# Steps of two feed-forwards and an attention on one core re-timed: probability products in two bursts, zeros written by ScalarE, bulk transfers later, layer norms started before their transposes

## The chip, the cores and the metric

The kernel runs on one core of one Trainium2 chip. The metric is the device time of one execution in microseconds (us). The engines are PE (TensorE: matmuls and transposes; PEld is its weight load), DVE (VectorE), ACT (ScalarE), POOL (GpSimd) and SP (SyncE, which here only issues DMAs). Each engine runs its own list of instructions in order, and semaphores tie the lists together.

## What is computed

Six blocks act in turn on `x` of shape (4, 512, 128), float32. Each first normalizes its input over the last axis (`_layernorm`).

```python
x = x + 0.5 * _L0_ffn_ref(_layernorm(x), ...)   # f0: 16 experts, top 4, plus a shared expert
x = x + _L0_attn_ref(_layernorm(x), ...)        # at: causal attention, 16 heads of 8
x = x + 0.5 * _L0_ffn_ref(_layernorm(x), ...)   # f1: the same weights as f0
x = x + 0.5 * _L1_ffn_ref(_layernorm(x), ...)   # m0: 8 experts, top 1, 256 rows each
x = x + _L1_attn_ref(_layernorm(x), ...)        # rg: gated linear recurrence
x = x + 0.5 * _L1_ffn_ref(_layernorm(x), ...)   # m1
# L0_ffn: hg, hu = x@Wg, x@Wu;  act = silu(hg)*hu;  y = sum_e cw[e] * act[e]@Wd[e] + shared;  returns x + y
# L0_attn: softmax(q k^T / sqrt(8) + causal mask) v, then the output projection
```

## The kernel before

**Tiling.** Tokens lie in four batches of 512 (four tiles of 128). In f0 and f1 a step is one chunk of 128 hidden units of one batch: chunk 0 of a batch is the shared expert, chunks 1 to 8 hold two experts each. So a feed-forward has 36 steps, nine for each batch. A step has these parts:

- `up` (PE, L1141 to L1143): six 128x512 matmuls, three each for gate and up, since every operand is split into a high and a low part (`xh`, `xl`, `wuh`, `wul`). They fill one of two pairs of PSUM banks (`GU`).
- `silu` (ACT, L625), then `mul` (DVE, L874), which reads the bank pair and writes a product buffer (`slot_of`). `up` of step n may start when `mul` of step n-2 is done.
- `weigh` (POOL, L525): the product times the experts' weights per token, which come by DMA into `cwb` (six buffers in `xf` and `cwb_own`); chunk 0 has none.
- `dn` (PE, L1216): the down matmuls of the step, into the sum of its batch. `add_y` (DVE, L879) adds a batch's sum to `xs`.

The products of f0 have nine buffers, those of f1 three.

**Beside the steps.** `front(key, i, st, b, steps)` puts named operations of a batch beside step numbers, and each engine's program walks the steps and does its share of what `beside` holds. The names are:

- `S`: statistics of the layer norm (DVE, L771 to L778), then the power on POOL (L510). `A`: the norm applied (DVE, L785, four tiles, into `xn`). `T`: the four transposes (PE, L1159), the high part copied by ACT (L608), the low part by DVE (L798), and in f0 and f1 half of `xn` added to `xs` (L793).
- `R`: the router's logits (PE, 12 small matmuls) and their sigmoid (ACT, L618). `r0` to `r4`: the choice of the experts (DVE, some 30 small instructions, the last L862). `W`: the weights transposed (PE, L1183) and copied (ACT, L649); SP writes them to `cw_rows` (L438) and reads them back spread over partitions (L444).
- In f1, for the block m0: `S`, `A`, `T`, `R1`, `m1`, `C`, `m2`, `m3` (its norm and router) and `D` (POOL's scatter of rows into `disp`).
- In f0 and at: `Q`, `K`, `V` (projections), `M` (the transposed row maxima), `OT`, `FT`, `PO` (the way out of the attention).

**The attention** runs 160 units (four batches, four groups of heads, ten pairs of a key tile and a query tile). Step i does `P1` of unit i (scores for the row maximum, L1256, with a mask matmul L1259 on the diagonal; DVE takes the maximum, L887), `P2` of unit i-17 (scores again, L1272; ACT takes the exponential, L634) and, for the group of unit i-20, `PV` for key tile k when the last unit of that k has come up (L1287: 128x32 stationary, 8 records). `P1` and `P2` share six PSUM banks in turn.

**Before the first step.** `arena_f` and `arena_r` hold weights first and the spread heads later; three of their quarters must be zero. In the kernel before, SP copies a zero tile into them by three DMAs of 2048 KB (L391). POOL waits for them at step 20 of f0, SP before it loads the first scores. SP also fills the two scatter targets `disp` with a constant (L396, 1056 KB each).

**Order.** Nothing is chosen at run time: these tables fix the order of every engine, and SP's program is its own list of waits and DMAs.

## Time and profile before

| what | value |
|---|---|
| median of 3 runs (lowest to highest) | 625.67 us (623.42 to 630.95) |
| the profiled execution, its span | 625.73 us, 624.0 us |
| busy: PE, PEld, DVE, ACT, POOL | 534.6, 381.5, 413.8, 250.0, 219.1 us |
| granted TensorE clock, mean of the core | 0.94 |

The span runs from the first to the last instruction in the profile; the time has some 1.7 us more around it. "Busy" of PE counts each matmul from its start to its modelled end, and neighbours overlap. The granted clock is 1.00 at 2.4 GHz and 0.50 at 1.2 GHz; a value between is a mean over a stretch that had both. In rows of the timeline the brackets at the end give the engine's idle time before the instruction and what ended it.

### The profile page before, as it was taken

How to read it: one execution, taken by the hardware profiler on the slowest of the kernel's cores; microseconds unless marked ns; L12 is line 12 of the kernel's file. 1: busy time of each engine (PE TensorE's matmuls, PEld its weight loads, DVE VectorE, ACT ScalarE, POOL GpSimd, SP SyncE). 2: the span in 40 equal slices, each digit the busy share in tenths (PEclk: the TensorE clock that was granted, in tenths of full speed). 3: DMA queues.
4: the chain of work that ended last, by engine and by line, in shares of the span. 5: the costliest groups of instructions: out<-in, count | busy, mean ns of one | idle time of the engine just before them, and what ended most of it. 6: DMA issues, size and time to landing. Idle time of an engine off the chain costs nothing. (4 is left out here: it accounts for less than half of the span.)

```text
span 624.0 us, 9616 instructions
## 1 busy us (share of the span) xinstructions
PE 534.6 (86%) x3287; PEld 381.5 (61%) x3287; DVE 413.8 (66%) x1239; ACT 250.0 (40%) x439; POOL 219.1 (35%) x239
## 2 busy tenths in 40 slices
PE   5765999987999998999998987898898996767893
PEld 3655987864455555545546876777648944355693
DVE  4649768349787786587734887975638636784481
ACT  4341242313665563666685235442213207320130
POOL 2007445331232221122233434537441631327144
PEclk9987999988999997999999999999989999775997
DMA  8983131623434224112417132213012130111200
GB/s 288 384 229 109 65 122 52 210 71 97 133 101 154 77 78 152 51 54 84 145 31 302 47 109 87 86 45 128 17 50 61 37 88 1 34 35 54 77 28 31
DMA packets 45328, 62.46 MB, mean 100 GB/s; under 512 B 5890, under 2 KB 22816, under 8 KB 45024
## 3 DMA queue, kind: packets, MB, share of 16 engines
q1 hardware_dynamic: 43232, 58.02, 29.4%
q0 software_dynamic: 2048, 3.83, 1.8%
q8 instruction: 26, 0.43, 0.3%
q14 instruction: 22, 0.18, 0.1%
HBM read 40.77 MB, written 15.07 MB: 89 GB/s over the span
## 5 line engine op out<-in xcount | busy, mean ns | idle before, releaser
L887 DVE TENSOR_REDUCE tile_max<-ps 128x4 f32<-128x512 f32 x160 | 104.3, 685 | 36.1 <-PE ps L1259 19.1
L625 ACT ACTIVATE sil<-ps 128x512 f32<-128x512 f32 x72 | 43.0, 597 | 93.2 <-PE ps L1143 93.2
L1256 PE MATMUL ps<-arena_r,qrow 128*128 128x512 f32 x160 | 71.8, 462 | 1.6 <-DVE xs L879 1.1
L634 ACT ACTIVATE arena_f<-ps 128x512 f32<-128x512 f32 x112 | 62.4, 598 | 25.8 <-PE ps L1272 25.6
L1272 PE MATMUL ps<-arena_r,krow 128*128 128x512 f32 x160 | 71.8, 457 | 0.8 <-issue 0.5
L1403 PE MATMUL ps<-maskb,identb 128*128 128x512 bf16 x247 | 62.6, 415 | 6.6 <-ACT mgb L600 5.2
L1141 PE MATMUL ps<-xh,wuh 128*128 128x512 f32 x144 | 64.4, 447 | 2.0 <-DVE act L874 1.9
L1216 PEld LDWEIGHTS ps<-wds,act 128*128 128x128 f32 x384 | 52.0, 200 | 11.8 <-POOL act L525 7.7
L1216 PE MATMUL ps<-wds,act 128*128 128x128 f32 x384 | 53.0, 284 | 7.1 <-POOL act L525 7.1
L1143 PE MATMUL ps<-xl,wuh 128*128 128x512 f32 x144 | 58.9, 409 | 0.0
L1142 PE MATMUL ps<-xh,wul 128*128 128x512 f32 x144 | 58.8, 408 | 0.0
L510 POOL TENSOR_TENSOR xs<-veps,mhalf 128x4 f32<-128x4 f32 x24 | 24.9, 1037 | 93.4 <-DVE veps L778 92.7
L525 POOL TENSOR_TENSOR act<-act,xf 128x512 f32<-128x512 f32 x28 | 36.5, 1305 | 51.7 <-DVE act L874 51.7
L533 POOL TENSOR_SCALAR_AFFINE_SELECT arena_f<-arena_f 128x512 f32<-128x512 f32 x32 | 20.4, 637 | 94.2 <-ACT arena_f L634 94.2
L874 DVE TENSOR_TENSOR act<-sil,ps 128x512 f32<-128x512 f32 x48 | 32.8, 684 | 30.4 <-ACT sil L625 29.8
L1256 PEld LDWEIGHTS ps<-arena_r,qrow 128*128 128x128 f32 x160 | 31.8, 200 | 34.4 <-DVE tile_max L887 22.5
L608 ACT CAST xh<-ps 128x512 fp32r<-128x512 f32 x24 | 14.1, 587 | 90.6 <-PE ps L1159 90.4
L1403 PEld LDWEIGHTS ps<-maskb,identb 128*128 128x128 bf16 x247 | 25.6, 105 | 38.9 <-issue 9.3
L1159 PE MATMUL ps<-cst,xn 128*128 128x128 f32 x96 | 17.4, 310 | 32.0 <-DVE xn L785 30.0
L785 DVE TENSOR_SCALAR xn<-xs 128x128 f32<-128x128 f32 x96 | 37.4, 474 | 4.5 <-POOL xs L510 4.5
L541 POOL DMA_INDIRECT disp<-xs,idx_s x32 | 31.9, 997 | 12.6 <-issue 7.2
L1272 PEld LDWEIGHTS ps<-arena_r,krow 128*128 128x128 f32 x160 | 30.9, 196 | 8.4 <-issue 3.4
(201 smaller groups left out, 1141.1 us busy)
## 6 DMA issues: line engine op xcount, KB each, us to landing
xf<-cw_rows SPq DMA_DIRECT2D x44, 256.0 KB, 3.9
cwb_own<-cw_rows SPq DMA_DIRECT2D x20, 256.0 KB, 3.8
arena_r<-qrow SPq DMA_DIRECT2D x2, 2048.0 KB, 17.7
arena_f<-in_w SPq DMA_DIRECT2D x2, 2048.0 KB, 10.1
qrow<-q_rows SPq DMA_DIRECT2D x16, 192.0 KB
arena_r<-k_rows SPq DMA_DIRECT2D x64, 48.0 KB
krow<-k_rows SPq DMA_DIRECT2D x16, 192.0 KB
arena_r<-q_rows SPq DMA_DIRECT2D x64, 48.0 KB
```

What stands on the lines that cost most here:

```text
L525: pool.tensor_tensor(a, a, cwb[m % CW_BUFS], ALU.mult).then_inc(cw_done, 1)
L625: sc.activation(sil[:, n % 2, :], GU[n % 2][:, 0, :], ACT.Silu).then_inc(silu_done, 1)
L634: sc.activation(pt[k][:, :, P * (t - k):P * (t - k) + P], src, ACT.Exp, scale=DH ** -0.5).then_inc(exp_done, 1)
L785: ins = v.tensor_scalar(tile(st, b, j), x[:, 0:P], x[:, R_MEAN:R_RSTD], x[:, R_RSTD:ROW], ALU.subtract, ALU.mult)
L887: v.tensor_reduce(tile_max[g % 2][:, t, k, :], src, X, ALU.max).then_inc(max_done, 1)
L1141: pe.matmul(dst, ah, bh, start=start, stop=False)
L1142: pe.matmul(dst, al, bh, start=False, stop=False)
L1143: return pe.matmul(dst, ah, bl, start=False, stop=stop)
L1216: ins = pe.matmul(YF[b % 2][:, P * j:P * j + P], slot_of(s, i)[:, P * j:P * j + P], wds[:, (k - 1) % NK, :], start=(k == 0 and j == 0), st ...
L1256: ins = pe.matmul(dst, qrow[g % 2][:, P * q:P * q + P], kz[g % 2][:, :, P * k:P * k + P], start=True, stop=(k < q))
L1272: pe.matmul(dst, krow[g % 2][:, P * k:P * k + P], qz[g % 2][:, :, P * t:P * t + P], start=True, stop=True).then_inc(p2_done, 1)
L1403: pe.matmul(SL[0], identb[:, :], maskb[:, :].unsqueeze(1).broadcast_to([P, 4, P]), start=True, stop=True)
```

## The change

- `PV` comes in two bursts for a group of heads: key tiles 0 and 1 together, later 2 and 3 together.
- The zeros are written by ACT, in twelve copies of 128x1024 from a zero tile, one beside each of the first twelve steps of f0. POOL waits for the first four before it sets the ones in `va`.
- The DMAs of `vec` and `b2s` and the two of `disp` move down SP's list: behind the weights of the second and of the third batch of f0.
- The tables: `S` and `A` stand further ahead of `T` in both feed-forwards; `S` and `A` of the second batch of the attention stand in f0; the router, `weigh` and `dn` come some steps later.
- f1 has five product buffers, and its `mul` waits for `dn` five steps back.
- In f0, `mul` of steps 4 to 8 stands behind what is beside the step, no longer ahead of it.

```diff
--- before.py
+++ after.py
@@ -233,52 +233,61 @@
-        L0_FRONT = [(-1, "S"), (0, "A"), (1, "T"), (2, "R"), (3, "r0"), (4, "r1"), (5, "r2"), (5, "r3"), (6, "r4"),
-                    (7, "W")]
-        L0_SECOND = [(4, "S"), (5, "A"), (6, "T"), (7, "R"), (7, "r0"), (8, "r1"), (8, "r2"), (9, "r3"), (9, "r4"),
-                     (10, "W")]
+        L0_SECOND = [(3, "S"), (4, "A"), (6, "T"), (8, "R"), (8, "r0"), (9, "r1"), (9, "r2"), (10, "r3"), (11, "r4"),
+                     (13, "W")]
+        L0_LATER = [(-4, "S"), (-3, "A"), (1, "T"), (3, "R"), (4, "r0"), (5, "r1"), (5, "r2"), (6, "r3"), (6, "r4"),
+                    (8, "W")]
+        L1_LATER = [(-4, "S"), (-3, "A"), (2, "T"), (4, "R"), (5, "r0"), (5, "r1"), (6, "r2"), (6, "r3"), (7, "r4"),
+                    (8, "W")]
         L1_FRONT = [(0, "S"), (2, "A"), (3, "T"), (4, "R1"), (5, "m1"), (6, "C"), (7, "m2"), (7, "m3")]
         front("pre", 0, ST_F0, 0, [(0, "S"), (2, "A"), (3, "T"), (5, "R"),
                                    (6, "r0"), (7, "r1"), (8, "r2"), (9, "r3"), (10, "r4")])
         put("f0", 6, "W", ST_F0, 0)
         front("f0", 0, ST_F0, 1, L0_SECOND)
         for b in range(2, B):
-            front("f0", NK * (b - 1), ST_F0, b, L0_FRONT)
+            front("f0", NK * (b - 1), ST_F0, b, L0_LATER)
 
 
         for i in range(-40, NU + V_LAG + 20):
-            for name, every, shift, count in (("S", UN * HG, -38, B), ("A", UN * HG, -35, B), ("T", UN * HG, -32, B),
+            for name, every, shift, count in (("S", UN * HG, -40, B), ("A", UN * HG, -37, B), ("T", UN * HG, -32, B),
                                               ("Q", UN * HG, -30, B), ("K", UN * HG, -23, B), ("V", UN * HG, -21, B),
                                               ("M", UN, UN + 2, NG), ("OT", UN, V_LAG + 15, NG),
                                               ("FT", UN * HG, V_LAG + 48, B), ("PO", UN * HG, V_LAG + 50, B)):
                 n, rest = divmod(i - shift, every)
+                if name in ("S", "A") and n == 1:
+                    continue
                 if rest == 0 and 0 <= n < count:
                     if i < 0:
                         put("f0", NF + 2 + i // 3, name, ST_AT, n)
                     elif i < len(STEPS):
                         put("at", i, name, ST_AT, n)
                     else:
-                        put("f1", (i - len(STEPS)) // 2, name, ST_AT, n)
+                        put("f1", {"OT": 0, "FT": 1, "PO": 3}[name], name, ST_AT, n)
+        front("f0", 24, ST_AT, 1, [(0, "S"), (2, "A")])
         front("at", NU - 60, ST_F1, 0, [(-6, "S"), (-3, "A"), (-2, "T"), (8, "R"), (9, "r0"), (10, "r1"), (11, "r2"), (13, "r3"),
                                         (15, "r4"), (18, "W")])
 
         def weighs_at(s, i):
-            if s or i >= 14:
-                return [i] if i < NF else []
-            return {0: [0], 8: [1, 2], 9: [3, 4], 10: [5, 6], 11: [7, 8], 12: [9, 10, 11], 13: [12, 13]}.get(i, [])
+            if s:
+                return [i - 1] if 1 <= i <= NF else []
+            first = {0: [0], 9: [1], 10: [2, 3], 11: [4, 5], 12: [6, 7], 13: [8, 9], 15: [10, 11], 16: [12, 13], 17: [14, 15],
+                     18: [16, 17], 20: [18], NF: [NF - 2, NF - 1]}
+            return first.get(i, [i - 2] if 21 <= i < NF else [])
 
         def downs_at(s, i):
-            if s or i >= 15:
-                return [i - 2] if i >= 2 else []
-            return {2: [0], 9: [1, 2], 10: [3, 4], 11: [5, 6], 12: [7, 8], 13: [9, 10], 14: [11, 12]}.get(i, [])
+            if s:
+                return [i - 3] if 3 <= i < NF + 1 else [NF - 2, NF - 1] if i == NF + 1 else []
+            first = {2: [0], 10: [1, 2], 11: [3, 4], 12: [5, 6], 13: [7], 14: [8], 16: [9, 10], 17: [11, 12], 18: [13, 14],
+                     19: [15, 16], 20: [17], NF: [NF - 4, NF - 3], NF + 1: [NF - 2, NF - 1]}
+            return first.get(i, [i - 4] if 22 <= i < NF else [])
 
         for b in range(1, B):
-            front("f1", NK * (b - 1) + (b == 1), ST_F1, b, L0_FRONT)
+            front("f1", NK * (b - 1), ST_F1, b, L1_LATER if b > 1 else
+                  [(0, "S"), (1, "A"), (2, "T"), (4, "R"), (5, "r0"), (6, "r1"), (6, "r2"), (7, "r3"), (7, "r4"), (9, "W")])
         for b in range(B - 1):
-            front("f1", NK * b + 11, ST_M0, b, [(0, "S"), (1, "A"), (2, "T"), (3, "R1"), (4, "m1"), (5, "C"),
-                                                (5, "m2"), (6, "m3")])
+            front("f1", NK * b + 12, ST_M0, b, [(0, "S"), (1, "A"), (3, "T"), (4, "R1"), (5, "m1"), (6, "C"), (6, "m2"), (7, "m3")])
             for j in range(TB):
-                put(*(("f1", NK * b + 19 + j) if b < B - 2 else ("m0", 1)), "D", ST_M0, TB * b + j)
+                put(*(("f1", NK * b + 21 + j) if b < B - 2 else ("m0", 1)), "D", ST_M0, TB * b + j)
         front("m0", 0, ST_M0, B - 1, L1_FRONT)
         for j in range(TB):
             put("m0", 7, "D", ST_M0, NT - TB + j)
@@ -329,8 +338,10 @@
...
@@ -329,8 +338,10 @@
                         slots.append(("P2", i - P_LAG))
                         plan_pe.append(("P2", 0, i - P_LAG))
                     g, n = divmod(i - V_LAG, UN)
-                    if i >= V_LAG and n in K_LAST:
-                        plan_pe.append(("PV", 0, TB * g + K_LAST.index(n)))
+                    if i >= V_LAG and n in K_LAST[1::2]:
+                        k = K_LAST.index(n)
+                        plan_pe.append(("PV", 0, TB * g + k - 1))
+                        plan_pe.append(("PV", 0, TB * g + k))
             if key in ("m0", "m1"):
                 for e in range(-1, E1 + 1):
                     if e + 1 < E1:
...
@@ -345,6 +356,7 @@
+        ZEROS = 12
@@ -359,7 +371,7 @@
         def slot_of(s, i):
-            return ring0[i % 9] if s == 0 else act[:, (NF + i) % 3, :]
+            return ring0[i % 9] if s == 0 else (ring0[0:3] + ring0[7:9])[i % 5]
                 sp.dma_start(stage[:, first:end], wup[:, first:end]).then_inc(in_wup[n], 16)
-            sp.dma_start(vec[:, :], vecs).then_inc(in_v, 16)
             sp.dma_start(wds[:, :, :], wdn).then_inc(in_p, 16)
             sp.dma_start(xs[:, TB:NT, 0:P], xv[:, TB:NT, :]).then_inc(in_xr, 16)
-            sp.dma_start(b2s[:, :, :], b2.partition_broadcast(P)).then_inc(in_v, 16)
-            sp.wait_ge(qrow_zero, 1)
-            nothing = qrow[0][:, :].bitcast(F32).unsqueeze(1).broadcast_to([P, 8, S])
-            for dst in (arena_f[:, 4096:8192], arena_r[:, 0:4096].bitcast(F32), arena_r[:, 4096:8192].bitcast(F32)):
-                sp.dma_start(dst.rearrange("p (n s) -> p n s", s=S), nothing).then_inc(arena_zero, 16)
             sp.wait_ge(w_lo, 3)
             sp.dma_start(stage[:, 0:PJ_N], proj).then_inc(in_w, 16)
-            sp.wait_ge(empty_set, 1)
-            for m in range(2):
-                sp.dma_start(disp[m].rearrange("(t p) d -> p t d", p=P),
-                             empty[:, :].unsqueeze(1).broadcast_to([P, NT, ROW])).then_inc(zeroed, 16)
 
             def rows_out(b):
                 for n, name in enumerate("QK"):
@@ -446,12 +448,19 @@
 
             for b in range(B - 1):
                 weights_in(0, b, range(1, NK))
+                if b == 1:
+                    sp.dma_start(vec[:, :], vecs).then_inc(in_v, 16)
+                    sp.dma_start(b2s[:, :, :], b2.partition_broadcast(P)).then_inc(in_v, 16)
+            sp.wait_ge(empty_set, 1)
+            for m in range(2):
+                sp.dma_start(disp[m].rearrange("(t p) d -> p t d", p=P),
+                             empty[:, :].unsqueeze(1).broadcast_to([P, NT, ROW])).then_inc(zeroed, 16)
             weights_in(0, B - 1, range(1, 7))
             rows_out(0)
             weights_in(0, B - 1, range(7, NK))
             sp.wait_ge(krow_zero, 2)
             sp.wait_ge(presets, PRESETS)
-            sp.wait_ge(arena_zero, 48)
+            sp.wait_ge(arena_zero, ZEROS)
             first_scores_in(0)
             second_scores_in(0)
             for g in range(NG):
...
+
+            def zero(n):
+                if n == 0:
+                    sc.wait_ge(qrow_zero, 1)
+                dst = (arena_f[:, 4096:8192], arena_r[:, 0:4096], arena_r[:, 4096:8192])[n // 4]
+                c = slice(1024 * (n % 4), 1024 * (n % 4) + 1024)
+                sc.copy(dst[:, c].rearrange("p (n s) -> p n s", s=S),
+                        qrow[0][:, :].bitcast(F32).unsqueeze(1).broadcast_to([P, 2, S])).then_inc(arena_zero, 1)
 
             def exp_unit(j):
                 g, n = divmod(j, UN)
...
+                    if key == "f0" and i < ZEROS:
+                        zero(i)
...
             def mul(s, i):
                 n = NF * s + i
                 v.wait_ge(silu_done, n + 1)
-                if s and i < 3:
+                if s and i < 5:
                     v.wait_ge(dn_done, NF)
                 elif s:
-                    v.wait_ge(dn_done, n - 2)
+                    v.wait_ge(dn_done, n - 4)
                 elif n >= 9:
                     v.wait_ge(dn_done, n - 8)
                 v.tensor_tensor(slot_of(s, i), sil[:, n % 2, :], GU[n % 2][:, 1, :], ALU.mult).then_inc(mul_done, 1)
...
                 for i in range(count):
                     if key == "at" and i < NU:
                         max_unit(i)
-                    if key == "f0" and 4 <= i < NK:
-                        mul(0, i)
                     besides(key, i)
                     if key == "f0" and i == NK:
                         half_in(ST_F0, 0)
-                        magnitude()
                         v.wait_ge(krow_zero, 2)
                         for n in range(2):
                             v.memset(krow[n][MAX_ROW:MAX_ROW + 1, :].bitcast(F32), 1.0).then_inc(krow_one, 1)
+                    if key == "f0" and i == 22:
+                        magnitude()
                     if key == "f0" and i == 11:
                         split_lo(pjl[:, :], stage[:, 0:PJ_N], pjh[:, :], 4)
...
-                        if i < NF and (key == "f1" or i >= NK):
+                        if i < NF and (key == "f1" or i >= 4):
```

How the lists of two engines differ at three places (names without buffer numbers; `ps` is PSUM).

DVE in f0 before, from the end of the first batch's router (`cwx`) through the norm of the second batch (`stats`, `xs`, `veps`, `xn`); `pair<-sil,ps` is a `mul`:

```order
L862 SCALAR_TENSOR_TENSOR cwx<-rank,tsum 128x4x16
L874 TENSOR_TENSOR pair<-sil,ps 128x512
L771 BN_STATS stats<-xs 128x6 x4
L774 BN_AGGR xs<-stats 128x2 x4
L778 TENSOR_SCALAR veps<-xs 128x4
L874 TENSOR_TENSOR pair<-sil,ps 128x512
L785 TENSOR_SCALAR xn<-xs 128x128 x4
L874 TENSOR_TENSOR pair<-sil,ps 128x512
L798 TENSOR_TENSOR xl<-ps,xh 128x512
```

The same place now:

```order
L881 SCALAR_TENSOR_TENSOR cwx<-rank,tsum 128x4x16
L790 BN_STATS stats<-xs 128x6 x4
L793 BN_AGGR xs<-stats 128x2 x4
L797 TENSOR_SCALAR veps<-xs 128x4
L804 TENSOR_SCALAR xn<-xs 128x128 x4
L893 TENSOR_TENSOR pair<-sil,ps 128x512
L790 BN_STATS stats<-xs 128x6 x4
L793 BN_AGGR xs<-stats 128x2 x4
L797 TENSOR_SCALAR veps<-xs 128x4
L893 TENSOR_TENSOR pair<-sil,ps 128x512
L817 TENSOR_TENSOR xl<-ps,xh 128x512
```

The norm of the second batch stands ahead of one `mul`, and the statistics of the third batch have come in behind it.

PE in the attention before, from the product of key tile 0 (32x512) to that of key tile 1 (32x384); `krow` is `P2`, `qrow` is `P1`, `cst,pair` the transposes of `OT`:

```order
L1287 MATMUL ps<-arena_f 32x512 x4
L1256 MATMUL ps<-arena_r,qrow 128x512
L1272 MATMUL ps<-arena_r,krow 128x512
L1256 MATMUL ps<-arena_r,qrow 128x512
L1259 MATMUL ps<-maskb,identb 128x512
L1295 MATMUL ps<-cst,pair 128x128 x4
L1272 MATMUL ps<-arena_r,krow 128x512
L1256 MATMUL ps<-arena_r,qrow 128x512
L1272 MATMUL ps<-arena_r,krow 128x512
L1287 MATMUL ps<-arena_f 32x384 x4
L1256 MATMUL ps<-arena_r,qrow 128x512
```

The same group now:

```order
L1313 MATMUL ps<-cst,pair 128x128 x4
L1290 MATMUL ps<-arena_r,krow 128x512
L1274 MATMUL ps<-arena_r,qrow 128x512
L1290 MATMUL ps<-arena_r,krow 128x512
L1305 MATMUL ps<-arena_f 32x512 x4
L1305 MATMUL ps<-arena_f 32x384 x4
L1274 MATMUL ps<-arena_r,qrow 128x512
```

The two products stand side by side, three steps later than the first one stood.

DVE in f0 before, the end of the fourth batch's router (`rank`, `tsum`, `cwx`) and the statistics for the first batch of the attention:

```order
L874 TENSOR_TENSOR pair<-sil,ps 128x512
L853 SCALAR_TENSOR_TENSOR rank<-left,sig 128x64
L855 TENSOR_REDUCE tsum<-rank 128x4
L856 TENSOR_SCALAR tsum<-tsum 128x4
L857 RECIPROCAL tsum<-tsum 128x4
L862 SCALAR_TENSOR_TENSOR cwx<-rank,tsum 128x4x16
L874 TENSOR_TENSOR pair<-sil,ps 128x512
L771 BN_STATS stats<-xs 128x6 x4
L774 BN_AGGR xs<-stats 128x2 x4
L778 TENSOR_SCALAR veps<-xs 128x4
```

The same place now (`left` is the router's part before):

```order
L940 MATCH_REPLACE left<-best,msk 128x20 x4
L872 SCALAR_TENSOR_TENSOR rank<-left,sig 128x64
L874 TENSOR_REDUCE tsum<-rank 128x4
L875 TENSOR_SCALAR tsum<-tsum 128x4
L876 RECIPROCAL tsum<-tsum 128x4
L881 SCALAR_TENSOR_TENSOR cwx<-rank,tsum 128x4x16
L790 BN_STATS stats<-xs 128x6 x4
L793 BN_AGGR xs<-stats 128x2 x4
L797 TENSOR_SCALAR veps<-xs 128x4
L790 BN_STATS stats<-xs 128x6 x4
L793 BN_AGGR xs<-stats 128x2 x4
L797 TENSOR_SCALAR veps<-xs 128x4
```

Behind the router's end stands no longer a `mul` and one set of statistics, but two sets, for the first two batches of the attention, with no `mul` between.

## Rows read from the trace of the kernel before

**Rows 1.** Windows by stage: stretch and its us, busy us and instructions, clock, DMA share, GB/s
```profile
27.60:136.30 108.70, 90.21 (x544) 79.15 (x543) 68.63 (x199) 33.53 (x52) 46.10 (x38) 0.94 0.44 135
136.30:151.60 15.30, 11.30 (x37) 6.67 (x37) 13.62 (x32) 3.27 (x6) 1.01 (x1) 0.78 0.10 31
151.60:328.60 177.00, 169.33 (x1064) 89.49 (x1065) 126.47 (x286) 108.60 (x208) 43.64 (x67) 0.97 0.33 99
328.60:447.60 119.00, 103.44 (x666) 90.01 (x667) 86.07 (x269) 49.25 (x70) 55.56 (x46) 0.99 0.31 106
```

**Rows 2.** Groups of PE that idled, 27.6 to 62.9 us: busy, mean ns, idle before, releasers
```profile
L1216 PE MATMUL ps<-wds,act 128*128 128x128 f32 x16 | 3.8, 431 | 6.0 <-POOL act L525 6.0
L1141 PE MATMUL ps<-wuh,xh 128*128 128x16 f32 x8 | 2.2, 272 | 3.5 <-DVE xl L798 3.5
L1159 PE MATMUL ps<-cst,xn 128*128 128x128 f32 x8 | 1.7, 354 | 4.9 <-DVE xn L785 4.9
```

**Rows 3.** The same view, 62.9 to 136.3 us, the first of four such groups
```profile
L1216 PE MATMUL ps<-wds,xd 128*128 128x128 f32 x64 | 8.4, 276 | 1.0 <-POOL xd L525 1.0
```

**Rows 4.** Timeline of PE in f0: start, us, instruction
```profile
30.87 1.09 PE L1159 MATMUL ps<-cst,xn 128*128 128x128 f32 x4 [3.25 <-DVE xn L785]
...
50.00 3.79 PE L1216 MATMUL ps<-wds,act 128*128 128x128 f32 x16 [6.03 <-POOL act L525]
```

**Rows 5.** Timeline of DVE in f0
```profile
27.00 0.86 DVE L771 BATCH_NORM_STATS2 stats<-xs 128x6 f32<-128x128 f32 x4
...
29.61 1.11 DVE L785 TENSOR_SCALAR xn<-xs 128x128 f32<-128x128 f32 x4 [0.55 <-POOL xs L510]
...
51.17 4.97 DVE L785 TENSOR_SCALAR xn<-xs 128x128 f32<-128x128 f32 x4
```

**Rows 6.** Timeline of POOL in f0
```profile
28.56 1.02 POOL L510 TENSOR_TENSOR xs<-veps,mhalf 128x4 f32<-128x4 f32 x1 [19.59 <-DVE veps L778]
47.71 1.01 POOL L510 TENSOR_TENSOR xs<-veps,mhalf 128x4 f32<-128x4 f32 x1 [18.14 <-DVE veps L778]
48.69 2.48 POOL L525 TENSOR_TENSOR act<-act,xf 128x512 f32<-128x512 f32 x2
```

**Rows 7.** Timeline of SP: the DMAs it issues, us of issuing
```profile
21.81 9.98 SPq L396 DMA_DIRECT2D disp<-empty  x2
31.83 3.70 SPq L438 DMA_DIRECT2D cw_rows<-cwt  x1
39.98 2.50 SPq L444 DMA_DIRECT2D xf<-cw_rows  x4
```

**Rows 8.** Table of DMA issues: how many, KB each, median us to landing
```profile
cw_rows<-cwt SPq DMA_DIRECT2D x8, 32.0 KB, 1.6
```

**Rows 9.** Timeline of PE, first steps of the attention
```profile
143.81 1.09 PE L1159 MATMUL ps<-cst,xn 128*128 128x128 f32 x4 [2.92 <-DVE xn L785]
```

**Rows 10.** Timeline of PE around products (L1287) inside and at the attention's end
```profile
191.78 0.85 PE L1287 MATMUL ps<-arena_f 128*32 128x384 f32 x8
192.57 0.51 PE L1256 MATMUL ps<-arena_r,qrow 128*128 128x512 f32 x1
192.91 0.39 PE L1141 MATMUL ps<-xh,pjh 128*128 128x512 f32 x1
193.14 0.39 PE L1142 MATMUL ps<-xh,pjl 128*128 128x512 f32 x1
...
326.87 0.85 PE L1287 MATMUL ps<-arena_f 128*32 128x384 f32 x8
327.54 0.61 PE L1287 MATMUL ps<-pt_b,arena_f 128*32 128x256 f32 x8
```

**Rows 11.** Groups of PE in f1, 328.6 to 447.6 us: the transposes
```profile
L1159 PE MATMUL ps<-cst,xn 128*128 128x128 f32 x24 | 3.8, 281 | 10.3 <-DVE xn L785 8.2 <-DVE pair L941 2.0
```

**Rows 12.** Window of the densest stretch of f1, columns as in the first group
```profile
364.00:390.40 26.40, 19.94 (x125) 16.77 (x124) 21.29 (x75) 9.78 (x14) 10.86 (x10) 1.00 0.23 72
```

**Rows 13.** Timeline of ACT: a copy of the zeros' size
```profile
11.32 1.05 ACT L595 CAST wuh<-arena_f 128x1024 fp32r<-128x1024 f32 x1
```

2 lines of the change are left out of this document (1 added, 1 removed).

## The prediction

> **What bounds the kernel now.** I read the windows by stage first. In both feed-forwards and in the attention PE has the most busy time: 90.2 of 108.7 us in the rest of f0, 169.3 of 177.0 in the attention, 103.4 of 119.0 in f1 [rows 1]. The stretch of 15.3 us at the attention's start is different: DVE is busy for 13.6 of it, PE for 11.3, at a mean granted clock of 0.78. So PE is the bound, and what can be won is its idle time, the time that it runs at the lower clock, and its own work. The groups of PE with the idle time before them come next, because they name who ended each wait. In f0 up to 62.9 us they add to 14.4 us (6.0 for POOL's weighed products, 3.5 for the low parts, 4.9 for a norm [rows 2]), then to some 4.0 us in four groups of 1.0 to 1.1 [rows 3]; in f1 the transposes alone wait 10.3 us [rows 11]. The stages behind f1 are the same in both programs, and I leave them out of the sum.
>
> **f0, first half.** PE waits 3.25 us for the norm of the second batch, then transposes at the lower clock: 1.09 us for the four, against 0.63 at 2.4 GHz in the later ones (24 take 3.8 us [rows 11]). The chain ahead is DVE's statistics from 27.00, POOL's power from 28.56 to 29.58, DVE's norm from 29.61 [rows 4 to 6]. The new list drops one `mul` from ahead of the statistics, which starts them some 0.6 us earlier; the chain of 3.7 us stays, and `mul` of step 4, which PE's next `up` needs, now stands behind it. I take a gain of 0.6 us, and PE still idles some 2.6 us and comes back at 1.2 GHz, as before. The wait for the low part (most of the 3.5 us [rows 2]) is replaced by waits for `mul` behind the norm of the third batch; gain 0.5.
>
> The large wait is 6.03 us before 50.00 [rows 4]. It has two causes, and both go. POOL makes the power for the third batch from 47.71, and the first weighed product starts only behind it, at 48.69 [rows 6]; the power waited for statistics that stand behind the router on DVE. In the new list they stand some steps ahead. And the weights came late: SP issued the two large `disp` writes from 21.81 to 31.79, only then the small write of the weights, whose data were back for reading at 39.98, 8.2 us after; the median of eight such writes is 1.6 us [rows 7, 8]. Without the zeros and `disp` ahead, the write goes out once ACT has copied the weights, before 31.83, and its loads 2 us on; PE needs the first product at 43.97 (50.00 less 6.03), or a little earlier now. So 6.0 us go. With them goes the stretch at 1.2 GHz behind the wait: 16 down matmuls took 3.79 us there, where 64 take 8.4 later, 2.1 for 16 [rows 3, 4]: 1.7, and some 0.5 for the transposes behind; and the two waits before 62 us, 1.67 and 1.47 (the rest of the 4.9 and of the 3.5 [rows 2]). Sum 0.6 + 0.5 + 6.0 + 2.2 + 3.1 = 12.4.
>
> Against it: POOL now weighs from 34 us on without a pause, and the third batch's norm comes there. The same four instructions took 1.11 us at 29.61 and 4.97 us at 51.17, beside POOL's products [rows 5, 6]. So I take 2 us off: 10.4. The Trainium skill ("SBUF — State Buffer", section "Who interferes with whom") says that DVE and POOL lock one port pair for whole instructions; the rows [rows 5] agree. By that rule each norm moved beside `weigh` costs DVE up to 3.9 us, as here; with all six such norms at that price some 8 us of the gain would be lost.
>
> **f0, second half.** The four waits (4.0 us) go where a norm or the `W` transposes ended them. But DVE gets pile-ups: with two `up` ahead at most, PE stalls when DVE puts more than about 1 us beyond PE's step between two `mul`. A set of statistics costs 1.5 us (27.00 to 28.56 [rows 5, 6]), a norm 1.1 to 2. The third batch's router now has the next statistics and the next norm inside it, and the fourth's ends with two sets of statistics, 3 us in a row. A steady step of PE takes 2.3 us (an `up` of 1.4 and a `dn` of 0.9). I estimate new stalls of 2.7 and 2 us, against 3 to 4 that go, and one late `mul` more: net -1.5 (a loss). **f0: 10.4 - 1.5 = 8.9**, with bounds 4 (no more than the 6.0 wait, less the 2) and 16.5 (all idle time of [rows 2, 3] and the 2.2, less the 2.6 of the first gap and the end's 1.1).
>
> **The zeros on ACT.** Twelve copies of 1.05 us [rows 13] are 12.6 us on an engine that is busy for 33.5 of 108.7 us [rows 1]. They lie between a `silu` and the next; ACT then has 1.65 us a step against PE's 1.4 to 2.3. I count nothing; if the cover fails in steps 8 and 9, where two table loads stand too, 1 us.
>
> **Late transfers.** SP issues the two `disp` writes when the third batch's loads are out, some ten us before the fourth's weights are ready. They took 10.0 us to issue in a full queue [rows 7], less in an empty one. The fourth batch's weights are needed four steps after their write, 9 us, and take about 6. So 0, bounds 0 and 4. The Trainium skill ("DMA: Bandwidth & Descriptors", section "Queues, rings and completion order") has each DMA engine take a queue's descriptors in ring order, so that a small write waits for bulk ahead of it; [rows 7, 8] show such a wait, 8.2 us against 1.6. By that rule this place could cost what the first batch lost, if the writes still ran when the fourth weights come.
>
> **The attention's start.** PE waits 2.92 us for a norm and restarts at 1.2 GHz [rows 9]. DVE sets the pace there (13.6 of 15.3 us [rows 1]): ten maxima, statistics, norm. Statistics and norm, 1.5 + 1.1, leave this stretch for f0. I take 2.5, bounds 1 and 3.5. The wait for the norm of f1's first batch (part of a later clock dip) stays: its table entry is unchanged.
>
> **The bursts.** A product between other matmuls costs more than its columns. From the second product to the next matmul are 0.79 us (192.57 less 191.78), from that one to the next 0.34, and only then the usual 0.23 (193.14 less 192.91). At the end of the attention, with no scores left, two products do stand side by side, and from one to the other are 0.67 us (327.54 less 326.87) [rows 10]. So a product that another follows saves 0.12 + 0.11, and its own entry costs some 0.09 less (an estimate, by the 0.11): some 0.3 us. Two of four in each of 16 groups: 32 x 0.3 = 9.6 us, if PE is the bound throughout. It isn't quite: DVE has 126.5 us of 177 and ACT 108.6 [rows 1], unevenly, and through a burst of 1.9 us (0.85 for the second product, some 1.06 for the longer first) they get nothing but what the six banks hold. I take **7**, bounds 0 and 9.6.
>
> **f1.** The transposes' waits are 8.2 us for norms and 2.0 at the start [rows 11]. The start changes kind: `OT` now comes before the first `up`, and waits for ACT's copy of the last sums (0.9 us), and the first norm's chain is as long as it was: 0. In the middle DVE is the limit: 21.3 us busy of 26.4 [rows 12], in many short instructions with a gap behind each, some 24 in all. So of the 6.5 us that PE idles there 1 to 2 can go, and of the 7 elsewhere (15.6 in all [rows 1], less 6.5 and 2.0) about 5; the routers of early batches are packed tighter (new stall, 2). The five buffers and the later `dn` free POOL's place in the chain, whose last wait is 1.1 us at the very end, and hide what is left. **f1: 5**, bounds -1 and 9.
>
> **The sum.** 8.9 + 2.5 + 7 + 5 = 23.4. Against the profiled execution: span 624.0 - 23.4 = 600.6, plus 1.7 around it, 602.3; that execution (625.73) stands at the median (625.67). Forecast **602 us**, own range 594 to 610.
>
> **Rivals.**
> - DVE takes over. Its work is the same and is only packed differently; in f1's middle it has hardly any slack, and in f0 the moved norms meet `weigh`. Then f0 gives 5, f1 0, the bursts 3 and the start 2.5: 10.5, 615 us. For it speak the 4.97 us of [rows 5] and the busy share of [rows 12]; against it that DVE as a whole has 69 of 109 us in f0.
> - The waits go nearly all, and the clock with them: 16.5 + 3.5 + 9.6 + 8 = 37.6, 588 us. For it: most PE waits are for single late norms; against it the first gap, whose chain stays.
> - The bursts don't do what they say, since a product after a product waits for its own semaphores as any other: 7 less, 609 us.
> - Slower than before. In each group of the attention ACT and DVE stand still through a burst, and PE then waits for their banks. A group takes 11.1 us now and needs 7.9 of DVE (177.0 and 126.5 over 16 [rows 1]); with both bursts idle (3.0) DVE is at 10.9. The other gains (16.4) are lost when a group takes 1.0 us longer than now. If the refill of the banks costs 1.7 more, as when ACT's and DVE's extra copies also fall behind the bursts, a group takes 12.6: 24 - 16.4 = 7.6 slower, 633 us. Against it: DVE has three maxima in the banks at a burst's begin, 2 us of work.
>
> **How the numbers follow.** Forecast 0.50, DVE takes over 0.22, nearly all waits go 0.16, bursts give nothing 0.09, slower 0.03. The range leaves out a part of the two ends: 588 to 617. A measurement of this kernel can tell about 2%, 12.5 us. Below 613 lie the forecast, the case of 588, that of 609 and some of 615: 0.80. Within 2%: 0.17. Slower: 0.03.
>
> **What the new profile would show.** PE's row before the first batch's weighed products has no wait of 6 us, and the small write of the weights lands in 2 us. The first transposes of the second batch still wait 2 to 3 us. PE shows new waits for DVE's `mul` behind the third and fourth routers of f0. Two products follow each other at 0.67 to 0.9 us 32 times, and the stretch from the first `P2` to the last product is 165 to 172 us. ACT's copies show 1.0 us. Transposes in f1 wait under 4 us. The forecast is wrong if DVE's moved norms take 5 us each, if PE's loads wait for `tile_max` behind each burst, or if the clock falls in places where it held.

## The result, and the profile after

The changed kernel took 618.32 us (median of 4 runs, 616.24 to 620.68), the kernel before 626.93 us in the runs beside it: a ratio of 0.9859, 95% interval 0.9811 to 0.9907. That is 1.4% faster: clear of the noise, and less than 2%. I had forecast 602 us with a range of 588 to 617, so the time lies outside it. The profiled execution after took 617.93 us, with a span of 616.2.

I cut both spans at the same work (stretches are those of one profiled execution each): the first `dn` matmul, the first `P1`, the first `P2`, the end of the last product and the end of f1's last `dn`. The first `dn` comes at 21.61 us before and at 20.90 after (19.1 to 21.8 in all runs, as the first loads arrive). I leave this prelude out of f0 from here on.

| stretch, us | forecast | before | after | difference |
|---|---|---|---|---|
| f0, first `dn` to first `P1` | -8.9 | 114.7 | 114.5 | -0.2 |
| start of the attention, to first `P2` | -2.5 | 15.3 | 12.8 | -2.5 |
| products, to the last one | -7 | 177.4 | 167.9 | -9.5 |
| f1, to its last `dn` | -5 | 118.5 | 124.4 | +5.9 |

Ahead of these four stretches after is 0.7 us shorter, and behind them 0.7 us again.

Windows of after by these stages; columns as in [rows 1], to which they answer:
```profile
20.90:135.38 114.48, 96.48 (x574) 83.50 (x572) 76.42 (x235) 43.89 (x65) 46.07 (x39) 0.96 0.41 123
135.38:148.18 12.80, 10.21 (x37) 6.05 (x37) 11.21 (x20) 3.17 (x6) 0.00 (x0) 0.87 0.12 38
148.18:316.06 167.88, 157.57 (x1070) 91.29 (x1070) 123.09 (x277) 106.98 (x208) 43.62 (x67) 0.99 0.34 105
316.06:440.45 124.39, 106.30 (x657) 93.38 (x658) 92.53 (x278) 49.35 (x70) 56.41 (x46) 0.95 0.29 101
```

f0 and f1 of before at the same cuts:
```profile
21.61:136.29 114.68, 96.07 (x573) 83.65 (x572) 73.05 (x222) 35.70 (x55) 46.10 (x38) 0.94 0.47 149
329.01:447.52 118.51, 102.95 (x658) 89.77 (x658) 86.07 (x269) 49.25 (x70) 55.19 (x46) 0.99 0.31 106
```
The attention gained more than I said, f1 lost, and f0 stands still. DVE's busy time in f1 rose from 86.1 to 92.5 us. One set of statistics (nine small instructions, some 1.5 us) has moved from the attention's end into it; the rest of the work is the same, and its six norms alone take 17.1 us in place of 11.1. That is the first clue. PE's time shows a second: of the 5.9 us, 2.5 are idle time (18.1 us against 15.6), and 3.4 are busy time for the same matmuls. The granted clock was 0.50 for 13.7 us of f1 in after (367.6 to 374.4 and 401.7 to 408.6), and for 3.4 us in before.

**f0.** The waits of PE, from its timeline in after (L1159 is now the first of an `up`, L1177 `T`, L893 `mul`, L804 the norm); they answer to [rows 2 to 4]:
```profile
29.57 1.00 PE L1177 MATMUL ps<-cst,xn 128*128 128x128 f32 x4 [2.64 <-DVE xn L804]
39.85 0.76 PE L1159 MATMUL ps<-xh,wuh 128*128 128x512 f32 x1 [4.04 <-DVE pair L893]
49.73 0.50 PE L1159 MATMUL ps<-xh,wuh 128*128 128x512 f32 x1 [1.66 <-DVE act L893]
...
72.89 0.50 PE L1159 MATMUL ps<-xh,wuh 128*128 128x512 f32 x1 [2.83 <-DVE pair L893]
...
102.27 0.50 PE L1159 MATMUL ps<-xh,wuh 128*128 128x512 f32 x1 [2.19 <-DVE pair L893]
```
The wait of 6.03 us for POOL is gone, and a wait of 4.04 us for `mul` stands in its place. DVE's timeline shows what `mul` stands behind (it answers to [rows 5]):
```profile
34.23 4.96 DVE L804 TENSOR_SCALAR xn<-xs 128x128 f32<-128x128 f32 x4
39.12 0.67 DVE L893 TENSOR_TENSOR pair<-sil,ps 128x512 f32<-128x512 f32 x1
```
POOL's timeline shows what ran beside it (it answers to [rows 6]):
```profile
31.50 1.01 POOL L519 TENSOR_TENSOR xs<-veps,mhalf 128x4 f32<-128x4 f32 x1 [3.23 <-DVE veps L797]
32.48 2.96 POOL L534 TENSOR_TENSOR act<-act,xf 128x512 f32<-128x512 f32 x2
35.40 2.49 POOL L534 TENSOR_TENSOR pair<-pair,xf 128x512 f32<-128x512 f32 x2
```
POOL starts to weigh at 32.48, the moment that the power is done, and the norm that waited for the same power runs beside it for 4.96 us. `mul` stands behind the norm. The small write of the weights is issued at 27.61 and its loads at 29.20, against 31.83 and 39.98 before [rows 7]. By the starts of `mul` of step 18, after is 5.1 us ahead (59.1 us behind the first `dn`, against 64.2), at that of step 27 only 1.0. But the later `dn` steps flatter it: PE has then done the down matmuls of 14 chunks, and before those of 17 (24 against 26 at step 27), at some 0.9 us a chunk. PE's waits say it without that. Those over 0.5 us up to 62.9 us fell from 14.4 us in all to 8.3; those behind rose from 3.7 (0.67, 1.03, 0.96, 1.05) to 9.0 (0.97, 0.92, 2.83, 2.19, 1.05, 1.06).

**f1.** PE's timeline has two long waits (L817 is the low part), where [rows 11] had shorter ones for norms:
```profile
368.09 0.34 PE L1159 MATMUL ps<-pjh,xh 128*128 128x8 f32 x1 [5.78 <-DVE xl L817]
...
402.85 0.34 PE L1159 MATMUL ps<-pjh,xh 128*128 128x8 f32 x1 [4.14 <-DVE xl L817]
```
DVE's timeline ahead of the first of them (L936 is a router part), in the stretch that [rows 12] show full:
```profile
363.73 0.42 DVE L936 MAX8 best<-msk 128x8 f32<-128x20 f32 x4
...
364.78 2.56 DVE L804 TENSOR_SCALAR xn<-xs 128x128 f32<-128x128 f32 x4
367.27 0.68 DVE L817 TENSOR_TENSOR xl<-ps,xh 128x512 fp32r<-128x512 f32 x1
```
The transposes of M00 (the first batch of m0) end at 360.0. Their low part, for which PE's `R1` waits, stands on DVE behind statistics, a `mul`, two router parts and the norm of the fourth batch.

**Bursts.** Two of them in PE's timeline of after (L1305 are products, 16 records for two); they answer to [rows 10]:
```profile
186.40 1.71 PE L1305 MATMUL ps<-arena_f 128*32 128x512 f32 x16
188.04 0.50 PE L1274 MATMUL ps<-arena_r,qrow 128*128 128x512 f32 x1
188.38 0.39 PE L1159 MATMUL ps<-xh,pjh 128*128 128x512 f32 x1
188.61 0.40 PE L1160 MATMUL ps<-xh,pjl 128*128 128x512 f32 x1
```
Two products take 1.64 us from the first to the next matmul, and that matmul again 0.34 to its neighbour, not 0.23. The pair pays this once. In before, apart, the same two take 1.00 and 0.78 us (the median of 16 groups), and each is followed by such a 0.34. So a pair saves 0.14 + 0.11 = 0.25 us; the later pair of a group saves as much (0.57 and 0.36 apart, 0.79 together), which makes 7.9 us for 32 pairs where nothing else bounds.

### The profile page after: what moved, and what is told of

Same layout as the page of the kernel before. It is cut to its first block and busy times, and to the rows that moved or that the text cites. A ratio compares the mean times of both kernels' runs of the same rounds, so it can differ in the third digit from the quotient of the medians.

```text
span 616.2 us, 9625 instructions
## 1 busy us (share of the span) xinstructions
PE 522.9 (85%) x3287; PEld 384.8 (62%) x3287; DVE 417.8 (68%) x1239; ACT 259.1 (42%) x451; POOL 218.9 (36%) x239
## 5 line engine op out<-in xcount | busy, mean ns | idle before, releaser
L906 DVE TENSOR_REDUCE tile_max<-ps 128x4 f32<-128x512 f32 x160 | 101.3, 683 | 27.1 <-PE ps L1274 14.1
L1159 PE MATMUL ps<-xh,wuh 128*128 128x512 f32 x144 | 65.6, 455 | 15.6 <-DVE pair L893 10.0
L1274 PE MATMUL ps<-arena_r,qrow 128*128 128x512 f32 x160 | 66.7, 429 | 4.2 <-DVE tile_max L906 3.2
L1290 PE MATMUL ps<-arena_r,krow 128*128 128x512 f32 x160 | 69.4, 446 | 1.0 <-issue 0.7
L1421 PE MATMUL ps<-maskb,identb 128*128 128x512 bf16 x247 | 61.0, 408 | 6.9 <-ACT mgb L609 5.5
L804 DVE TENSOR_SCALAR xn<-xs 128x128 f32<-128x128 f32 x96 | 47.4, 574 | 5.5 <-POOL xs L519 5.5
L1274 PEld LDWEIGHTS ps<-arena_r,qrow 128*128 128x128 f32 x160 | 30.8, 193 | 22.0 <-issue 10.2
L1159 PEld LDWEIGHTS ps<-xh,wuh 128*128 128x128 f32 x144 | 29.2, 203 | 22.8 <-DVE pair L893 11.6
L1234 PEld LDWEIGHTS ps<-wds,act 128*128 128x128 f32 x272 | 36.6, 197 | 3.6 <-POOL act L534 0.7
L893 DVE TENSOR_TENSOR act<-sil,ps 128x512 f32<-128x512 f32 x34 | 23.2, 684 | 22.8 <-ACT sil L634 22.3
L550 POOL DMA_INDIRECT disp<-xs,idx_s x32 | 33.1, 1035 | 12.6 <-issue 7.3
L1234 PE MATMUL ps<-wds,act 128*128 128x128 f32 x272 | 36.8, 280 | 0.5 <-POOL act L534 0.5
L534 POOL TENSOR_TENSOR act<-act,xf 128x512 f32<-128x512 f32 x20 | 26.1, 1307 | 24.8 <-DVE act L893 24.7
```

Source lines behind the costliest of these rows:

```text
L550: pool.indirect_dma_start(out=disp[m], out_offset=bass.IndirectOffsetOnAxis(ap=idx_s[:, t:t + 1], axis=0), in_=xs[:, t, :], in_offset=None ...
L804: ins = v.tensor_scalar(tile(st, b, j), x[:, 0:P], x[:, R_MEAN:R_RSTD], x[:, R_RSTD:ROW], ALU.subtract, ALU.mult)
L906: v.tensor_reduce(tile_max[g % 2][:, t, k, :], src, X, ALU.max).then_inc(max_done, 1)
L1159: pe.matmul(dst, ah, bh, start=start, stop=False)
L1234: ins = pe.matmul(YF[b % 2][:, P * j:P * j + P], slot_of(s, i)[:, P * j:P * j + P], wds[:, (k - 1) % NK, :], start=(k == 0 and j == 0), st ...
L1274: ins = pe.matmul(dst, qrow[g % 2][:, P * q:P * q + P], kz[g % 2][:, :, P * k:P * k + P], start=True, stop=(k < q))
```

## The experiments

Sixteen kernels ran. The table has the ratio to the kernel before with its interval, and the stretches of each profiled execution in us. The last column is DVE's time for the 24 tiles of the six norms that lie in f1. Kernels with the same f1 give 123.9 to 126.5 us (after, e3, e5, e9, e14) and 118.5 to 120.4 (before, e1, e2, e4, e12); with the same f0 they differ by up to 1.8 us (e12 and e15, with 20.5 and 13.7 us of it at half clock). So a difference under 2 to 3 us between two stretches says little by itself.

| kernel | ratio | f0 | start | products | f1 | norms in f1 |
|---|---|---|---|---|---|---|
| before | 1 | 114.7 | 15.3 | 177.4 | 118.5 | 11.1 |
| after | 0.9859 (0.9811, 0.9907) | 114.5 | 12.8 | 167.9 | 124.4 | 17.1 |
| e1_bursts | 0.9846 (0.9794, 0.9898) | 114.1 | 15.4 | 170.4 | 120.4 | 11.0 |
| e2_f1_old | 0.9837 (0.9778, 0.9897) | 114.3 | 12.0 | 171.4 | 120.1 | 11.1 |
| e3_f0_old | 0.9897 (0.9833, 0.9960) | 114.8 | 12.4 | 171.3 | 126.5 | 17.1 |
| e4_both_old | 0.9849 (0.9797, 0.9901) | 115.9 | 12.2 | 171.3 | 118.5 | 11.1 |
| e5_hold | 0.9863 (0.9822, 0.9905) | 112.4 | 12.0 | 171.3 | 123.9 | 17.0 |
| e6_m0_first | 0.9805 (0.9747, 0.9863) | 114.5 | 12.5 | 172.4 | 118.7 | 16.6 |
| e7_old_buffers | 0.9868 (0.9826, 0.9910) | 114.7 | 12.7 | 172.0 | 121.8 | 11.5 |
| e8_buffers_alone | 0.9880 (0.9831, 0.9929) | 114.4 | 12.7 | 167.6 | 125.7 | 16.1 |
| e9_early_f10 | 0.9867 (0.9819, 0.9916) | 114.5 | 12.8 | 167.0 | 125.3 | 17.1 |
| e10_weigh_now | 0.9822 (0.9780, 0.9864) | 114.5 | 12.9 | 171.3 | 121.2 | 11.5 |
| e11_mended | 0.9718 (0.9673, 0.9762) | 115.0 | 12.1 | 167.7 | 115.5 | 11.0 |
| e12_power | 0.9767 (0.9709, 0.9826) | 112.5 | 12.6 | 169.9 | 120.1 | 11.1 |
| e14_late_t | 0.9835 (0.9796, 0.9874) | 114.5 | 12.0 | 168.4 | 124.1 | 17.1 |
| e15_best | 0.9643 (0.9612, 0.9674) | 110.7 | 12.2 | 168.2 | 116.5 | 11.0 |
| e16_thin_after | 0.9462 (0.9424, 0.9501) | 102.6 | 12.0 | 171.2 | 111.4 | 8.2 |
| e17_thin_before | 0.9610 (0.9567, 0.9653) | 106.8 | 15.1 | 178.2 | 107.3 | 8.3 |

### One part alone, and parts undone

**e1_bursts**, the kernel before with
```diff
-                    if i >= V_LAG and n in K_LAST:
-                        plan_pe.append(("PV", 0, TB * g + K_LAST.index(n)))
+                    if i >= V_LAG and n in K_LAST[1::2]:
+                        k = K_LAST.index(n)
+                        plan_pe.append(("PV", 0, TB * g + k - 1))
+                        plan_pe.append(("PV", 0, TB * g + k))
```


> The kernel before with the products in two bursts and nothing else. Theory A (the attention's 12 us less are the bursts' 9.5 and the start's 2.5): 9 to 10 us less than before, 617 us; the stretch from the first P2 to the last product falls from 177.4 to 168 us, the start stays at 15.3. Theory B (the attention gained from the other lists too, the bursts alone give what I forecast): 7 us less, 620 us. Rival (bursts give nothing by themselves, the six banks run dry without the earlier maxima): 627 us.

The stretch fell by 7.0 us, as theory B and the prediction have it. In this execution the clock was 0.50 for 13.7 us of the stretch, in that of before for 10.2, in that of after for 3.4. Seven other kernels with the bursts and 13.7 to 17.1 us at half clock (e2 to e7, e10) lie at 171.3 to 172.4 us. So the bursts are worth 5 to 7 us with no allowance for the clock; the 7.9 us of the 32 pairs above is the estimate that doesn't hang on it. This one edit gives the whole measured ratio of the change (0.9846 against 0.9859).

**e2_f1_old**, f1 as before in the kernel after:
```diff
-            return ring0[i % 9] if s == 0 else (ring0[0:3] + ring0[7:9])[i % 5]
+            return ring0[i % 9] if s == 0 else act[:, (NF + i) % 3, :]
...
-            front("f1", NK * (b - 1), ST_F1, b, L1_LATER if b > 1 else
+            front("f1", NK * (b - 1) + (b == 1), ST_F1, b, F1_FRONT)
```
(F1_FRONT is L0_FRONT of before; M0's lists, `weigh`, `dn` and the waits of `mul` follow.)

> The kernel after, with f1 as it stood before: its lists of steps, weigh and down steps, and three product buffers. Theory A (f1's new lists themselves cost the 5.9 us by which f1 became longer, through the low parts of M00 and M01 that stand behind routers and a norm on DVE): f1 from 124.4 back to 118.5 us, 612.4 us in all. Rival (f1 is longer through what stands ahead of it, the zeros or late transfers or the bursts at its start): f1 stays near 124, 618 us.

**e3_f0_old** undoes the lists of f0 in the same way, **e4_both_old** both.

> The kernel after, with the lists of f0 as they stood before (steps, weigh and down steps, mul ahead of the other work in steps 4 to 8); zeros by ScalarE, late transfers, and the early statistics and norm of the attention's second batch stay. Theory A (the late transfers alone remove most of the 6.0 us wait, and the new lists of f0 give it back through norms beside weigh and mul behind them): f0 from 107.8 to 102 us, 612 to 613 us in all. Rival (the wait of 6.0 us needs the power made early: with the old lists it stays at 5 us or more, as POOL makes the power at 47.7 us): f0 108 us, 618 us.

> The edits of the two kernels before this one together: the kernel after with the lists of both feed-forwards as before; what is left of the change are the bursts, the start of the attention, the zeros by ScalarE and the late transfers. Theory A (effects add): 606 to 607 us. Rival (f0 needs the early power, f1 as by its own run): 612 us.

f1 returns to 118.5 to 120.1 us with its old lists and is 126.5 with the new ones behind an old f0: theory A holds for f1. e3_f0_old and e4_both_old, timed side by side, differ by f1 alone, and their medians by 4.8 us (623.1 and 618.3). The total of e2_f1_old didn't follow (ratio 0.2% below after's, inside the intervals); its products took 3.5 us more than in after's profiled execution. The total of e4_both_old met neither theory (606 to 607, or 612 us). For f0 the rival won (the wait is 6.01 us in e3_f0_old). PE's timeline of e4_both_old (L1238 is `dn`, L536 `weigh`):
```profile
47.87 1.44 PE L1238 MATMUL ps<-wds,act 128*128 128x128 f32 x5 [5.84 <-POOL act L536]
```
And POOL's (L521 is the power):
```profile
45.58 1.01 POOL L521 TENSOR_TENSOR xs<-veps,mhalf 128x4 f32<-128x4 f32 x1 [18.39 <-DVE veps L799]
46.56 2.48 POOL L536 TENSOR_TENSOR act<-act,xf 128x512 f32<-128x512 f32 x2
```
With the weights early and the power late the wait is 5.84 us, so the late transfers by themselves gave none of the 6 us. The reverse, an early power with the transfers still ahead, was not run. In before the first loads are issued at 39.98 and such loads land a median 3.3 us later, so the first product (2.5 us) would have been ready near 45.8, against a need at 43.97: an estimate of 1.8 us that the late weights would have kept.

### What stands on DVE, and beside what

**e5_hold**, after; POOL in f0 waits for each norm before it weighs on:
```diff
+                    if name == "A" and key in ('f0',):
+                        pool.wait_ge(ln_xn, ln[st, b] + 1)
```


> The kernel after; in f0 POOL waits for each norm (batches 2 and 3, and the attention's batches 0 and 1) before it goes on to the next weighed product, so the four norms no longer run beside the weighed products. Theory A (the norm of the third batch takes 4.96 us only because POOL's products run beside it, and PE's wait of 4.0 to 4.9 us behind it comes from that): that norm 1.1 to 1.5 us, the wait before the sixth or seventh up below 1.5 us, the waits of 2.8 and 2.2 us shorter by 1 to 2 us each; POOL starts weighing some 1.5 to 3 us later without anyone waiting for it; f0 4 to 6 us shorter, 613 us in all. Rival 1 (POOL is short of time: what DVE wins, PE then waits for weighed products): f0 unchanged, 618 us. Rival 2 (the four instructions take long for another reason): norm still near 5 us.

The norm fell from 4.96 to 1.11 us, so POOL's products made it long. But PE's wait became 5.07 us. PE's timeline, then DVE's:
```profile
43.86 0.80 PE L1161 MATMUL ps<-xh,wuh 128*128 128x512 f32 x1 [5.07 <-DVE xd L895]
```
```profile
32.80 1.11 DVE L806 TENSOR_SCALAR xn<-xs 128x128 f32<-128x128 f32 x4
...
36.48 1.37 DVE L848 TENSOR_TENSOR sfc<-sig,b0s 128x64 f32<-128x64 f32 x1 [0.85 <-ACT sig L629]
37.88 1.17 DVE L850 TENSOR_TENSOR gt<-sfc 128x32 f32<-128x32 f32 x1
38.97 1.30 DVE L851 TENSOR_TENSOR gt<-sfc 128x32 f32<-128x32 f32 x1
40.31 1.17 DVE L852 TENSOR_TENSOR gt<-gt 128x16 f32<-128x16 f32 x1
41.40 1.30 DVE L853 TENSOR_TENSOR gt<-gt 128x16 f32<-128x16 f32 x1
42.62 0.16 DVE L854 TENSOR_TENSOR gt<-gt 128x16 f32<-128x16 f32 x1
```
POOL's timeline beside it:
```profile
36.46 2.54 POOL L534 TENSOR_TENSOR pair<-pair,xf 128x512 f32<-128x512 f32 x2
38.95 2.49 POOL L534 TENSOR_TENSOR pair<-pair,cwb_own 128x512 f32<-128x512 f32 x2
41.40 1.27 POOL L534 TENSOR_TENSOR xd<-xd,xf 128x512 f32<-128x512 f32 x1
```
Five small instructions of the router, of 0.16 to 0.22 us when POOL rests, took 1.2 to 1.4 us each beside its products: one instruction of DVE for one of POOL. `mul` reads PSUM and keeps its 0.68 us (39.72 us in after, beside a product). The Trainium skill ("SBUF — State Buffer", section "Who interferes with whom") says that a DVE `tensor_tensor` with two SBUF inputs, or a `tensor_scalar` in a two-port mode, contends with POOL, and that one with at most one SBUF input outside those modes doesn't; these rows agree. So keeping one norm clear only moves the price to what stands next. f0 won 2.1 us, not the 4 to 6 that theory A had, and the total nothing (618.5 us).

**e6_m0_first**, after; in f1 M0's `front` loop stands ahead of the feed-forward's:
```diff
+        for b in range(B - 1):
+            front("f1", NK * b + 12, ST_M0, b, [...])
         for b in range(1, B):
             front("f1", NK * (b - 1), ST_F1, b, L1_LATER if b > 1 else
...
-        for b in range(B - 1):
-            front("f1", NK * b + 12, ST_M0, b, [...])
```


> The kernel after; in f1, in steps that hold work of a feed-forward batch and of M0, M0's stands first, so that the low parts of M00 and M01 no longer stand behind two router parts (and, for M00, the norm of the fourth batch). Nothing else moves. Theory A (the waits of 5.8 and 4.1 us are this queue on DVE): both fall to 1 to 2 us, the stretch at half clock behind the first goes; f1 from 124.4 to 117 to 119 us, 612 us in all. Rival (DVE is the limit through this stretch, so whatever stands first, the wait moves to the next mul): f1 stays above 122 us, 617 us or more.

The same two waits in PE's timeline of e6_m0_first, 5.78 and 4.14 in after:
```profile
368.48 0.24 PE L1159 MATMUL ps<-pjh,xh 128*128 128x8 f32 x1 [2.24 <-DVE xl L817]
...
400.88 0.24 PE L1159 MATMUL ps<-pjh,xh 128*128 128x8 f32 x1 [3.09 <-DVE xl L817]
```
f1 fell by 5.7 us, 4.6 of them in these two waits, and the time at half clock in it from 13.7 to 10.2 us. Theory A holds for the stretch: it was the order on DVE, though the waits are still 2.2 and 3.1 us, not 1 to 2. The total moved less (615.5 us, where 612 was expected); its interval and that of after overlap.

**e7_old_buffers** (new lists; old buffers, `weigh` and `dn` steps) and **e8_buffers_alone** (the reverse, with M0's lists one step later than before) split f1's change; **e10_weigh_now** takes back the later `weigh` step alone:
```diff
-                return [i - 1] if 1 <= i <= NF else []
+                return [i] if i < NF else []
```


> The kernel after, in f1 with three product buffers and the weigh and down steps of before, but the new lists of f1's norms and routers. Theory A (the buffers hide some of DVE's pile-ups: without them the new lists cost more): f1 125 to 128 us, 619 to 621 us in all. Theory B (the buffers do nothing, the new lists alone make f1 longer): f1 124 us, 618 us. Rival (the later down steps themselves cost, by one more turn between a product and the add that closes a batch): f1 120 us, 614 us.

> The kernel after, in f1 with five product buffers and the later weigh and down steps, but the lists of norms and routers as before (M0's one step later, as its statistics need the later add). Theory A (the lists alone cost): f1 near 118.5 to 120 us as before, 613 us in all. Rival (buffers give, and the lists took it away): f1 115 to 117 us, 610 us. Other rival (the later down steps cost): f1 122 us or more.

> The kernel after with the weigh step of f1 as before (the product of step i weighed in step i, not in i+1); five product buffers, later down steps and the new lists stay. In the kernels with the later weigh step the six norms in f1 took 16.1 to 17.1 us in all, in those without it 11.1 to 11.5. Theory A (a later weigh stands right behind the power on POOL, so beside the norm that waits for the same power, and takes DVE's time): norms back to 11 to 12 us, f1 from 124.4 to 120 to 122 us, 615 us in all. Rival (the later down steps and adds cost, not the weigh step): norms 11 to 12 us, f1 stays at 124 us, 618 us.

Only the rivals had it that the later steps cost, and they meant the `dn`. The cost is there: with the old lists the later steps make f1 125.7 us, and without them the new lists take 121.8. But e10_weigh_now names another piece. With five buffers and the later `dn`, but `weigh` in its own step, f1 is 121.2 us, below the 123.9 to 126.5 of the kernels with the whole new f1, and the norms are back at 11.5. The 121.2 us are within the noise of e7_old_buffers, so the buffers and the later `dn` show no effect beside it. The mechanism, in POOL's timeline of e8_buffers_alone:
```profile
354.40 1.01 POOL L521 TENSOR_TENSOR xs<-veps,mhalf 128x4 f32<-128x4 f32 x1 [5.65 <-DVE veps L799]
355.38 1.26 POOL L536 TENSOR_TENSOR act<-act,cwb_own 128x512 f32<-128x512 f32 x1
356.60 1.26 POOL L536 TENSOR_TENSOR act<-act,xf 128x512 f32<-128x512 f32 x1
```
and in DVE's (router parts, the last when POOL rests):
```profile
355.80 0.87 DVE L861 TENSOR_SCALAR gt<-gt 128x16 f32<-128x16 f32 x1
356.71 1.18 DVE L862 TENSOR_SCALAR gt<-gt 128x16 f32<-128x16 f32 x1
357.81 0.21 DVE L868 TENSOR_TENSOR msk<-sfc,gt 128x64 f32<-128x64 f32 x1
```
When `weigh` belongs to the step's own product, POOL waits behind the power until DVE reaches `mul`, and DVE does its router and norm meanwhile. One step later the product is ready, and POOL weighs just when DVE comes with them.

**e12_power**, e4_both_old with the third batch's statistics in step 5, not 8:
```diff
-            front("f0", NK * (b - 1), ST_F0, b, L0_LATER)
+            front("f0", NK * (b - 1), ST_F0, b, [(-4 if b == 2 else -1, "S")] + L0_LATER[1:])
```


> The kernel with the old lists of both feed-forwards (late transfers, zeros by ScalarE, bursts and the start of the attention stay) and one entry changed: the statistics of f0's third batch in step 5 instead of 8, ahead of the router, so that POOL makes the power early. Theory A (the wait of 5.8 to 6.0 us hung on the power alone, as late transfers without it left it at 5.8 us): the first weighed product starts near 33 us, the wait falls to 1 to 2 us; but the products now run beside the router's small instructions, which then take about 1.2 us each in place of 0.2, so a new wait of 2 to 4 us for a mul or a low part appears: f0 from 135.1 to 132 to 134 us, 615 us in all. Rival (no new wait): f0 ends at 129 us, 611 us. Rival 2 (the wait has another cause): still 5 to 6 us.

POOL weighed from 31.88 us. The wait of 5.8 us went, and one of 4.20 us came, as theory A has it:
```profile
50.12 1.08 PE L1205 MATMUL ps<-cst,cwx 128*128 128x128 f32 x4 [4.20 <-DVE cwx L883]
```
f0 is 3.4 us shorter than in e4_both_old, at the same 20.5 us of half clock, and the median 5.0 (613.3 and 618.3, not timed side by side). With the transfers late, the power was what the 6 us hung on. And with one moved entry f0 is 112.5 us, where all of its new lists give 114.5.

**e16_thin_after** and **e17_thin_before** cut POOL's weighed products to 16 of 512 columns; the rest stays unweighed:
```diff
-                pool.tensor_tensor(a, a, cwb[m % CW_BUFS], ALU.mult).then_inc(cw_done, 1)
+                pool.tensor_tensor(a[:, 0:16], a[:, 0:16], cwb[m % CW_BUFS][:, 0:16], ALU.mult).then_inc(cw_done, 1)
```


> The kernel after with POOL's weighed products of both feed-forwards done on 16 of 512 columns: the rest is left unweighed, order and semaphores stay. To be read beside the same edit of the kernel before. Theory A (POOL's products beside DVE take back the gain: the router's small instructions and the norms stand still for them): norms 1.1 us everywhere, f0 from 114.5 us (first down to first score) to 104 to 107 us; f1 from 124.4 to 116 to 118 us; and the edit is worth more here than in the kernel before, by 5 to 8 us in f0. Rival (DVE's own packing does it): f0 stays above 110 us, f1 above 121 us.

> The kernel before with the same cut: POOL's weighed products on 16 of 512 columns, the rest left unweighed. Theory A (the old lists lose little to POOL's products in DVE, and most of f0's 6.0 us wait is POOL's power and the late weights): f0 from 114.7 us to 109 to 112 us, f1 from 118.5 to 116 to 117 us, 617 us in all. Rival (the old lists gain as much as the new ones): f0 106 us or less, 611 us.

f0 and f1 of e16_thin_after, then of e17_thin_before:
```profile
21.61:124.18 102.57, 93.41 (x573) 81.82 (x572) 60.87 (x234) 43.92 (x65) 12.48 (x39) 0.97 0.44 137
307.36:418.78 111.42, 104.00 (x658) 92.33 (x658) 72.93 (x278) 49.24 (x70) 22.15 (x46) 0.95 0.32 113
```
```profile
20.48:127.27 106.79, 95.39 (x574) 84.11 (x572) 59.38 (x222) 35.68 (x55) 11.38 (x38) 0.94 0.51 164
320.53:427.85 107.32, 101.39 (x658) 89.63 (x658) 71.32 (x269) 49.24 (x70) 21.24 (x46) 0.98 0.33 117
```
Both kernels gain. In f0 the products cost 11.9 us after (114.5 less 102.6) and 7.9 before (114.7 less 106.8). Without them the new lists of f0 are 4.2 us shorter than the old; with them 4.0 us of that go back. In f1 they cost 13.0 and 11.2, and without them the new lists are still 4.1 us longer: there something else is the larger part, by e6_m0_first the order on DVE. These are the prices of all that the products hold up, PE's own waits for POOL among them; DVE's share isn't apart. The expectations had f0 of e16_thin_after at 104 to 107 us and a difference of 5 to 8 us between the two edits; it is 4.0. The medians, timed side by side, differ by 9.9 us (595.1 and 605.0), those of after and before by 8.6: in the totals the products took back little more than 1 us of the change.

### The clock in the attention, and the kernel that the runs point to

**e9_early_f10** moves the norm of f1's first batch one step up, **e14_late_t** its transposes two steps down as well (the edit of e14_late_t):
```diff
-        front("at", NU - 60, ST_F1, 0, [(-6, "S"), (-3, "A"), (-2, "T"), (8, "R"), ...
+        front("at", NU - 60, ST_F1, 0, [(-6, "S"), (-4, "A"), (0, "T"), (8, "R"), ...
```


> The kernel after with one entry changed: in the attention the norm of f1's first batch stands one step earlier, ahead of the low part of K and not behind it. In the executions seen so far PE waits 2.3 us for this norm near 232 us; behind that wait the granted clock was 0.5 for some 8 us in six kernels with the bursts (171.3 to 172.4 us from the first P2 to the last product) and stayed at 1.00 in two, after among them (167.9 and 167.6). Theory A (the wait brings the clock down, when it does): the wait falls below 1 us, no stretch at half clock near 235 us, the stretch of the products takes 165 to 166 us, 614 to 615 us in all. Rival (the clock falls there whatever PE does, or the wait moves to the next low part): 171 us or 168 us as by chance, 617 us.

> The kernel after; in the attention the norm of f1's first batch one step earlier and its transposes two steps later, so that they stand behind V of the last batch and not right behind K, whose low part they waited for (1.8 us with the norm alone moved). Theory A (the clock falls near 235 us in some executions because PE waits there): no wait over 1 us between 228 and 240 us, granted clock 1.00 there, the products' stretch 165 to 166 us, 615 to 616 us in all, with less spread between executions. Rival (the wait comes back behind V or the clock falls anyway): 167 to 171 us.

Windows of e2_f1_old, then of e14_late_t; columns as in [rows 1], with the granted clock third from the right:
```profile
228.00:232.00 4.00, 2.06 (x14) 1.07 (x6) 3.47 (x10) 1.08 (x2) 2.40 (x4) 1.00 0.72 229
232.00:236.00 4.00, 2.88 (x16) 2.34 (x17) 3.03 (x7) 1.08 (x2) 0.00 (x0) 0.86 0.92 291
236.00:240.00 4.00, 4.00 (x25) 2.32 (x25) 0.00 (x0) 1.03 (x3) 0.00 (x0) 0.50 0.20 63
240.00:244.00 4.00, 4.00 (x19) 2.70 (x17) 3.32 (x6) 3.49 (x8) 0.63 (x1) 0.78 0.01 2
```
```profile
232.00:236.00 4.00, 3.25 (x31) 2.22 (x31) 2.15 (x5) 0.62 (x3) 0.32 (x1) 1.00 0.92 298
236.00:240.00 4.00, 3.35 (x16) 2.01 (x15) 3.11 (x6) 3.85 (x9) 0.76 (x1) 1.00 0.44 136
```
In e2_f1_old PE waits 2.36 us up to 232.42 and 0.70 soon after, and the granted clock falls from 1.00 to 0.50 while it works on. A first wait of 2.34 to 2.36 us stands in all twelve profiled executions with the bursts and the old norm. In ten of them the clock fell there, between 0.3 us before the wait's end and 2.5 us after it, for 6.8 to 10.2 us. In after and e8_buffers_alone it held there and fell some 16 us later, for 3.4 us (after):
```profile
250.00:255.00 5.00, 5.00 (x33) 3.23 (x32) 2.78 (x11) 3.07 (x5) 0.00 (x0) 0.66 0.25 79
```
All ten had a later fall as well, so their time at half clock in the stretch is 10.2 to 17.1 us. The stretch took 167.9 and 167.6 us in the two, and 169.9 to 172.4 in the ten. With the norm moved the wait is 1.8 us (e9, e11) or 1.1 (e14, e15), and the clock held there in all four; but it fell in each of them between 245 and 263 us, for 3.4 to 6.8 us in all, and the stretch took 167.0 to 168.4. In the medians e9_early_f10 and e14_late_t don't differ from after, and neither met its expectation. So it is likely by the profiles, and not shown in the time, that the wait brings the early fall when there is one; shortening it doesn't keep the clock up. That the clock tells in the time is seen elsewhere: of the kernel before's executions timed beside the experiments, the seven with a mean granted clock of 0.916 to 0.919 took 630.1 to 630.9 us, the five with 0.940 or more 623.4 to 626.8.

**e11_mended** is after with e6's order, e7's buffers and steps and e9's norm. **e15_best** adds f0 of e12_power and e14's transposes.

> The kernel after with three things: M0's work ahead of the feed-forward's in shared steps of f1, three product buffers with the weigh and down steps of before in f1, and the norm of f1's first batch one step earlier in the attention. Theory A (each does what its own run shows: M0 first 6 us of f1, buffers and weigh step 2 to 3 us, the early norm up to 5 us): f1 115 to 117 us, attention 165 to 168 us, 608 to 610 us in all, faster than both kernels. Rival (M0 first and the old weigh step mend the same waits): f1 118 to 119 us, 612 us.

> What the runs point to, in one kernel: bursts, start of the attention, zeros by ScalarE, late transfers; f0 with its old lists and the third batch's statistics in step 5; f1 with the new lists, M0's work first in shared steps, and the old buffers, weigh and down steps; the transposes of f1's first batch behind V. Theory A (effects add): f0 2 us shorter than in the mended kernel of 609.1 us, attention 165 to 167 us: 605 to 607 us. Rival (the old lists of f0 gain by an execution's chance only, and the clock falls anyway): 609 to 611 us.

e11_mended took 609.1 us, e15_best 606.25 (median of 6, 604.61 to 607.56), 3.6% under the kernel before and, by the ratios, 2.2% under after. The total is as theory A has it, but not by its parts: f0 is 110.7 us, 4.3 less than in e11_mended where 2 were expected, and the attention's stretch 168.2, not 165 to 167; f1 is 116.5.

## Why the prediction was wrong

- **f0, first half (10.4 forecast).** The waits that I named went: 0.6 at the first gap, the low part, the 6.03 us. The step that failed is the price against it, "So I take 2 us off". I priced one norm and took that from the gain as though it were met once. But POOL's products run from 32.5 us on beside everything with inputs in SBUF that DVE has there. The wait for POOL became one for `mul`, 4.04 us, and 1.66 us ten us later. PE's waits up to 62.9 us fell by 6.1 us, where the forecast had 10.2 less 2. The 2.2 us for the clock didn't come either: PE's busy time in f0 is 96.1 us before and 96.5 after, and the clock is at 0.50 behind the new waits (39.9 to 43.3, 74.1 to 77.5 us).
- **A cause too many.** "It has two causes, and both go": e4_both_old shows that the late transfers alone give nothing while the power is late (5.84 us). Whether late weights would have cost the 1.8 us estimated above, with an early power, no run shows.
- **f0, second half (-1.5 forecast).** I named the places (behind the third and the fourth router) and the sizes (2.7 and 2 us; 2.83 and 2.19 measured), and then set waits of 3 to 4 us against them. 2.7 went (0.67, 1.03, 0.96), but 0.97 and 0.92 us came ahead of the first stall, and 1.05 for a low part behind the second: the waits there grew by 5.3 us. The rule of the Trainium skill that I had weighed, all six norms at such prices, "some 8 us of the gain would be lost", came nearest in size (8.7 of the 8.9 us were missing), but not in its terms: six norms at 3.9 us are 23 us of DVE, and I never worked out how 8 follows. Of f0's norms one took 4.96 us, as one did before (4.97), the others 1.11 to 3.14; router instructions paid as well.
- **Start (2.5), zeros and late transfers (0).** The start is right: 15.3 to 12.8 us. f0 with its old lists took 115.9 and 114.8 us with zeros by ScalarE and late transfers (e4_both_old, e3_f0_old), and 114.7 and 114.1 without (before, e1_bursts): no gain, and at most a cost inside the spread.
- **Bursts (7).** The size was right, the price per pair a little high: 0.25 us, not 0.3, so 7.9 us for 32, and 7.0 in e1_bursts. The 9.5 us of the one profiled execution hold some 2.3 us of clock: 6.8 us less at half clock than in before, at the rate at which 10.2 us less took 3.4 off (167.9 us in after against 171.3 in e4_both_old), an estimate. That part is chance.
- **f1 (5; measured 5.9 the other way, below the bound of -1).** Two steps failed. "In the middle DVE is the limit", which I had from [rows 12], should have led to the question what the low part of M00 stands behind; that one queue cost 5.7 us (e6_m0_first). And "The five buffers and the later `dn` free POOL's place in the chain" has no such effect: the later `weigh` that goes with them cost some 3 us with the new lists (e10_weigh_now), and the later steps together 5.6 with the old (125.7 of e8_buffers_alone against 120.1 of e2_f1_old). The clock in f1 was a term that I left out: 3.4 of the 5.9 us are PE's busy time. "... if the clock falls in places where it held" was among my own signs of being wrong, and it fell so at 74.1 and 367.6 us.
- **The sum.** Of the 23.4 us forecast, 8.7 are missing in f0 and 10.9 in f1; the attention gave 2.5 more, and 1.5 came from outside the stretches: 7.8 by the spans. The upper bound of f0 was also added wrong (its terms give 16.9, not 16.5), with no effect. The rival "DVE takes over" (615 us, chance 0.22) told the right story, and even it had f1 at 0.

## What to carry to other kernels

Ask of each instruction that is moved what its engine's neighbour does at that moment: on this kernel a 0.2 us instruction of DVE with its inputs in SBUF costs 1.2 us beside a POOL product, and POOL's idle wait was the cover that DVE's short instructions lived from. Count in PE's waits, not in the starts of products, when work behind them has been put off. A product that is ready early isn't free to be processed early. And where an engine is nearly full, order within a step matters more than the step: put first what the bounding engine waits for.

## What the runs showed of the hardware

- DVE and POOL alternated one instruction for one beside POOL's products of 1.27 us: router instructions of 0.16 to 0.22 us took 1.2 to 1.4 us each (e5_hold), and the four tiles of a norm 4.96 us in place of 1.11 (after). `mul`, which reads PSUM, kept its 0.68 us.
- Around the end of a wait of 2.34 to 2.36 us PE's granted clock fell to 0.50 in ten of twelve executions of programs that are alike there; where it held, it fell some 16 us later. The stretch took 169.9 to 172.4 us in the ten and 167.6 and 167.9 in the two.
- Products of the attention put side by side in pairs saved 0.25 us a pair: 0.14 at the change from one to other matmuls, and 0.11 at the next matmul's neighbour.
